# Attention scores of two heads as two 64-row tiles, and probabilities normalised on the GpSimd

## The edit

Q and k halves get two buffers each and are read in place: a unit's scores are six matmuls of 64 rows (three part products for each of two heads, the heads taking turns) in place of four of 128 rows. The product of the two low parts is no longer computed. The stacking DMAs go. The normalising moves from VectorE to the GpSimd, and the GpSimd's writes of the expert queue, eight in a row before, are put one into each of eight units.

```diff
-        nat = {m: sb(f"a_{m}_halves", [P, 2, N], F32R) for m in "qk"}
-        q_st = sb("a_q_stack", [P, 2, 2, N], F32R)
-        k_st = sb("a_k_stack", [P, 2, 2, 2, N], F32R)
+        q_nat, k_nat = (sb(f"a_{m}_halves", [P, 2, 2, N], F32R) for m in "qk")
+        nat = {"q": q_nat, "k": k_nat}
...
             def scores(b, u):
...
                 if qb == 0:
-                    pe.wait_ge(stacked[p % 2], b * (STACKS * PAIRS // 2) + STACKS * (p // 2 + 1))
-                for h in range(2):
-                    lhsT = q_st[:, p % 2, h, qb * P:(qb + 1) * P]
-                    nc.tensor.matmul(s_ps[:, u % S_RING, h, :], lhsT, k_st[:, p % 2, h, 0, :], start=True, stop=False)
-                    last = nc.tensor.matmul(s_ps[:, u % S_RING, h, :], lhsT, k_st[:, p % 2, h, 1, :], start=False, stop=True)
+                    pe.wait_ge(pj_evac, heads_split(b, p))
+                s = p % 2
+                for n, (hq, hk) in enumerate(((0, 0), (0, 1), (1, 0))):
+                    for h in range(2):
+                        rows = slice(h * DH, (h + 1) * DH)
+                        last = nc.tensor.matmul(s_ps[:, u % S_RING, h, :], q_nat[rows, s, hq, qb * P:(qb + 1) * P],
+                                                k_nat[rows, s, hk, :], start=n == 0, stop=n == 2)
                 last.then_inc(s_done, 1)
...
-            def normalise(b, u):                       # VectorE
-                dve.wait_ge(rden_ready, b * UNITS + (u + 1))
-                for h in range(2):
-                    pr = probs[:, u % P_RING, h, 0:(u % NB + 1) * P]
-                    last = nc.vector.tensor_scalar(pr, pr, rden[:, u % P_RING, h:h + 1], None, ALU.mult)
-                last.then_inc(normed, 1)
...
-                    if stack_before is not None:
-                        act.wait_ge(*stack_before)
+                    if b is not None:
+                        act.wait_ge(s_done, b * UNITS + NB * (which - 1))
...
+            def normalise(b, u):                       # GpSimd
+                pool.wait_ge(rden_ready, b * UNITS + (u + 1))
+                pool.sem_inc(turnstile, 1)
+                for h in range(2):
+                    pr = probs[:, u % P_RING, h, 0:(u % NB + 1) * P]
+                    last = nc.gpsimd.tensor_scalar(pr, pr, rden[:, u % P_RING, h:h + 1], None, ALU.mult)
+                last.then_inc(normed, 1)
...
             def batch(b, steps):                       # GpSimd
                 for u in range(steps):
+                    if has_unit(b, u + 1):
+                        normalise(b, u + 1)
+                    if has_unit(b, 0):
+                        if u == ENTER_AT - 1:
+                            copy_entries(b)
+                        if ENTER_AT <= u < ENTER_AT + PER:
+                            enter(b, u - ENTER_AT)
...
-            def stack_q(par):
-                for h in range(2):
-                    for part in range(2):
-                        sp.dma_start(raw(q_st[HALF[part], par, h, :]), raw(nat["q"][HALF[h], part, :])).then_inc(stacked[par], 16)
-            def stack_k(par):
-                for h in range(2):
-                    for to in range(2):
-                        sp.dma_start(raw(k_st[HALF[to], par, h]), raw(nat["k"][HALF[h]])).then_inc(stacked[par], 16)
```

More of the change, by code:

```diff
@@ L814, in phase_attention @@
     S_RING, P_RING = 2, 4
-    STACKS = 16 * 8
     with ExitStack() as cx:
@@ L869, in phase_attention @@
         hi_done = sem("a_hi_done")
-        stacked = [sem("a_stacked0"), sem("a_stacked1")]
         s_done = sem("a_s_done")
@@ L941, in highs_before, with heads_split @@
             return b * (2 * PAIRS) + (4 + 2 * (u // NB) + max(u % NB - 2, 0))
+        def heads_split(b, p):
+            if known(b):
+                n = b * PAIRS + p
+                return AHEAD.index(("k", n, 0)) + 1 if n < 2 else uses_before(*divmod((n - 2) * NB + 3, UNITS)) + 1
+            return uses_before(b, (p - 2) * NB + 3) + 1
         block = cx.enter_context(nc.Block())
@@ L1062, in low @@
                     return
-                hi, lo = nat[kind][:, 0, :], nat[kind][:, 1, :]
+                hi, lo = nat[kind][:, which % 2, 0, :], nat[kind][:, which % 2, 1, :]
                 dve.wait_ge(hi_done, highs + 1)
@@ L1121, in _ @@
             mask(0, 1)
-            for step in (add_eps, invert, normalise):
-                step(0, 0)
+            add_eps(0, 0)
+            invert(0, 0)
             def batch(b, steps):
@@ L1139, in batch @@
                         low(piece_at(u), highs_before(b, u))
-                    if summed:
-                        normalise(b, u + 1)
                     if qb == 3 and has_pair(b, p - 1):
@@ L1157, in split_x, with high @@
                 nc.scalar.copy(x_hi[:], x_sb[:]).then_inc(xhi_done, 1)
-            def high(piece, used, stack_before, b):
+            def high(piece, used, b):
                 kind, which, half = piece
@@ L1171, in high @@
                 else:
-                    if stack_before is not None:
-                        act.wait_ge(*stack_before)
-                    nc.scalar.activation(nat[kind][:, 0, :], pj_ps[:], ACT.Copy, scale=SCALE if kind == "q" else 1.0)\
+                    if b is not None:
+                        act.wait_ge(s_done, b * UNITS + NB * (which - 1))
+                    nc.scalar.activation(nat[kind][:, which % 2, 0, :], pj_ps[:], ACT.Copy, scale=SCALE if kind == "q" else 1.0)\
                         .then_inc(hi_done, 1)
@@ L1209, in _ @@
                     weights_high(2 if n == 0 else 3)
-                high(piece, n, (stacked[0], STACKS) if piece[1] == 1 and piece[0] in "qk" else None, None)
+                high(piece, n, None)
                 if n == FIRST_SCORES:
@@ L1222, in batch @@
                     if has_piece(b, u):
-                        high(piece_at(u), uses_before(b, u),
-                             (stacked[(p + 1) % 2], b * (STACKS * PAIRS // 2) + STACKS * ((p + 1) // 2 + 1)), b)
+                        high(piece_at(u), uses_before(b, u), b)
                     if has_unit(b, u + S_RING):
@@ L1236, in _ @@
             PER = TOP_K * NB
+            ENTER_AT = 2 * NB + 3
             entries = env.entry[:].rearrange("p (k t) o -> p k t o", k=TOP_K)
@@ L1244, in _, with copy_entries, enter @@
                 nc.gpsimd.tensor_tensor(lo, stage(n), hi.bitcast(F32), ALU.subtract).then_inc(w_ready[n], 1)
-            def enter(b):
+            def normalise(b, u):
[5 more added lines that the diff above has]
+                last.then_inc(normed, 1)
+            def copy_entries(b):
+                pool.wait_ge(scattered, b * (16 * PER))
+                pool.sem_inc(turnstile, 1)
                 nc.gpsimd.tensor_copy(entry8[:], entries[:, :, bass.ds(b * NB, NB)]).then_inc(slots_copied, 1)
                 nc.gpsimd.tensor_copy(slot8[:], slots[:, :, bass.ds(b * NB, NB)]).then_inc(slots_copied, 1)
[L1250 to L1258, removed]
+            def enter(b, n):
+                if n == 0:
+                    pool.wait_ge(slots_copied, b * 2 + 2)
+                    pool.sem_inc(turnstile, 1)
+                k, j = divmod(n, NB)
+                nc.gpsimd.indirect_dma_start(
+                    out=env.queue_dram, out_offset=bass.IndirectOffsetOnAxis(ap=slot8[:, k, j:j + 1].bitcast(U32), axis=0),
+                    in_=entry8[:, k, j, :], in_offset=None, bounds_check=env.SLOTS - 1, oob_is_err=False,
+                    compute_op=ALU.bypass).then_inc(scattered, 16)
+            normalise(0, 0)
             def add_part(b, g, half, used):
@@ L1280, in batch @@
                     kind, g, half = piece_at(u)
-                    if u == 2 * NB + 2 and has_unit(b, 0):
-                        enter(b)
-                        if not has_unit(b, UNITS):
-                            pool.sem_inc(entered, 1)
[L1285 to L1291, removed]
+                    if has_unit(b, u + 1):
[5 more added lines that the diff above has]
+                            enter(b, u - ENTER_AT)
+                        if u == ENTER_AT + PER + 2 and not has_unit(b, UNITS):
+                            pool.wait_ge(scattered, (b + 1) * (16 * PER))
+                            pool.sem_inc(entered, 1)
+                    if kind == "o" and has_piece(b, u):
+                        if g == 0 and half == 0 and has_pair(b, -1):
+                            pool.wait_ge(ao_out, b * 16)
+                            pool.sem_inc(turnstile, 1)
+                        add_part(b, g, half, uses_before(b, u))
+                    if u == 2 * NB + 1 and has_pair(b, -1):
                         add_batch(b)
@@ L1308, in one @@
                 return t[b] if isinstance(b, int) else t[bass.ds(b, 1)].rearrange("o p j d -> (o p) j d")
-            def raw(t):
-                return t.bitcast(F32)
-            HALF = (slice(0, DH), slice(DH, P))
-            def stack_q(par):
-                for h in range(2):
-                    for part in range(2):
```

(5 more changed lines are left out.)

## What the kernel has to compute

```python
xn = layernorm(x)
q, k, v = split_heads(xn @ Wq), split_heads(xn @ Wk), split_heads(xn @ Wv)   # 16 heads of 64
s = einsum('bhid,bhjd->bhij', q * 64**-0.5, k)
gm = max(s, axis=-1)
p = where(causal_mask, 0.0, exp(s - gm))
out = einsum('bhij,bhjd->bhid', p, v) / (sum(p, axis=-1) + 1e-8)
attention = out.reshape(B, N, 1024) @ Wo + bo
```

## Baseline

| what | value |
|---|---|
| time, median of 3 launches (lowest to highest) | 3045.94 us (3041.99 to 3049.96) |
| span of the profiled launch | 3044.2 us |
| TensorE busy | 2825.1 us, 93% |
| VectorE busy | 2072.7 us, 68% |
| ScalarE busy | 1682.7 us, 55% |
| GpSimd busy | 550.5 us, 18% |
| mean granted TensorE clock | 0.988 of full speed |

### Its profile

The page is one execution under the profiler, slowest core; times in us unless marked ns, Lnnn a source line. Parts: engine busy times, 40 slices in busy tenths (PEclk is TensorE's granted clock), DMA queues, the critical chain, the costliest instruction groups (busy, mean ns, idle before and its releaser), DMA issues. The chain is left out here.

```text
span 3044.2 us, 52504 instructions
## 1 busy us (share of the span) xinstructions
PE 2825.1 (93%) x17305; PEld 2318.3 (76%) x17305; DVE 2072.7 (68%) x4604; ACT 1682.7 (55%) x3921; POOL 550.5 (18%) x456
## 2 busy tenths in 40 slices
PE   6999999969999999999999999999999999789998
PEld 5888888856777777777777777777777777589997
DVE  6555555457877777787877777777777787554442
ACT  3444444336666666666666666666666666554442
POOL 3211122020102021010110111202101021223332
PEclk9999999989999999999999999999999999999999
DMA  4212222044544445454454454545445444443431
GB/s 158 69 69 76 71 79 71 29 109 99 114 103 111 111 110 118 108 112 108 109 114 107 110 113 103 116 111 110 111 103 114 108 110 109 103 117 72 111 71 20
DMA packets 162830, 301.87 MB, mean 99 GB/s; under 512 B 31279, under 2 KB 86848, under 8 KB 162702
## 3 DMA queue, kind: packets, MB, share of 16 engines
q1 hardware_dynamic: 141422, 281.62, 36.3%
q0 software_dynamic: 21280, 18.89, 4.3%
HBM read 60.23 MB, written 39.06 MB: 33 GB/s over the span
## 5 line engine op out<-in xcount | busy, mean ns | idle before, releaser
L1074 DVE TENSOR_REDUCE a_nmax<-a_s_ps 128x2 f32<-128x1024 f32 x512 | 623.0, 1217 | 220.8 <-PE a_s_ps L982 201.6
L1182 ACT ACTIVATE a_probs<-a_s_ps,a_nmax 128x128 f32<-128x128 f32 (+3 forms) x1024 | 529.6, 525 | 163.0 <-DVE a_s_ps L1082 150.9
L981 PE MATMUL a_s_ps<-a_k_stack,a_q_stack 128*128 128x512 f32 x1024 | 430.4, 420 | 135.6 <-DMA a_k_stack<-a_k_halves 103.6
L1097 DVE TENSOR_SCALAR a_probs<-a_probs,a_rden 128x128 f32<-128x128 f32 (+3 forms) x1024 | 407.4, 440 | 9.2
L982 PE MATMUL a_s_ps<-a_k_stack,a_q_stack 128*128 128x512 f32 x1024 | 404.8, 395 | 0.0
L981 PEld LDWEIGHTS a_s_ps<-a_k_stack,a_q_stack 128*128 128x128 f32 x1024 | 193.7, 189 | 268.2 <-DMA a_k_stack<-a_k_halves 103.5
L1269 POOL TENSOR_TENSOR a_ao<-a_ao,a_part 128x512 f32<-128x512 f32 x96 | 127.5, 1328 | 1333.9 <-ACT a_part L1166 1333.9
L992 PE MATMUL a_pt_ps<-ident,a_probs 128*128 128x128 f32 x2560 | 364.5, 273 | 3.0 <-ACT a_pT L1192 2.9
L992 PEld LDWEIGHTS a_pt_ps<-ident,a_probs 128*128 128x128 f32 x2560 | 311.3, 141 | 73.5 <-issue 4.7
L1192 ACT COPY a_pT<-a_pt_ps 128x256 f32<-128x256 f32 (+3 forms) x256 | 177.4, 693 | 201.8 <-PE a_pt_ps L992 201.8
L960 PE MATMUL a_pj_ps<-a_x_hi,a_w_hi 128*128 128x512 f32 x512 | 226.9, 443 | 14.6 <-DVE a_x_lo L1056 10.2
(11 more groups left out here) (163 smaller groups left out, 6730.5 us busy)
## 6 DMA issues: line engine op xcount, KB each, us to landing
a_k_stack<-a_k_halves SPq DMA_DIRECT2D x512, 256.0 KB
a_q_stack<-a_q_halves SPq DMA_DIRECT2D x512, 128.0 KB
pT<-in_L_ffn_W SPq DMA_DIRECT2D x14, 1024.0 KB, 6.5
n_x<-in_L_attn_x SPq DMA_DIRECT2D x16, 512.0 KB, 6.4
n_base<-in_L_attn_x SPq DMA_DIRECT2D x16, 512.0 KB, 4.3
xnT_dram<-n_xnT SPq DMA_DIRECT2D x16, 512.0 KB, 5.5
h_dram<-n_h SPq DMA_DIRECT2D x16, 512.0 KB, 5.1
out<-n_base SPq DMA_DIRECT2D x16, 512.0 KB, 2.9
```

The source lines that it names most:

```text
L981: nc.tensor.matmul(s_ps[:, u % S_RING, h, :], lhsT, k_st[:, p % 2, h, 0, :], start=True, stop=False)
L1074: nc.vector.tensor_reduce(nmax[:, u % P_RING, :], s_ps[:, u % S_RING], AX_X, ALU.max, negate=True)\
L1097: last = nc.vector.tensor_scalar(pr, pr, rden[:, u % P_RING, h:h + 1], None, ALU.mult)
L1182: last = nc.scalar.activation(probs[:, u % P_RING, h, 0:n], s_ps[:, u % S_RING, h, 0:n], ACT.Exp, bias=nmax[:, u % P_RING, h:h + 1], accum ...
```

## Expected

TensorE was taken to bound the attention; matmul gain (119 us) and switching (100 to 150) about cancel, leaving 102 us of wait less some 20 coming back: 3046 - 82 = 2964 us. Predicted 2965 us, range 2870 to 3070.

## Measured

New time over old: 0.9655, so faster.

The changed kernel takes 2942.76 us (median of 4 launches, 2940.45 to 2946.14) against 3047.95 for the kernel before, measured beside it: ratio 0.9655, 95% interval 0.964 to 0.967, a gain of 105 us. The profiled launch has a span of 2941.0 us, 103.2 less than before.

What follows compares the result with a forecast made beforehand.

Steps and rivals of the forecast that it cites:

- The cause of the gain: Attention stage: TensorE sets the time; its 101.9 us wait for the stacking transfer should go once halves are read directly.
- Shorter matmuls against changes of tile shape: Scores: paired row tiles gain 0.23 us a unit, 119 us in all; two shape changes cost 100 to 150 us, about cancelling.
- Some 20 us coming back as waits for the exponentials: TensorE in attention: of the 102 us wait removed, some 20 us return as waits for the exponentials.
- VectorE bounds little: Normalising moved off VectorE: it gets 407 us of work less, but does not bound, so nothing is counted.
- The GpSimd keeping up: Normalising on GpSimd: two heads under 2.7 us, 1.7 on average, in a step of about 3.9 us; should keep up.
- The other way that the prediction named: Scores' row tiles run one after the other: 240 us more, time about 3300 us; chance of slower overall 0.24.

## Afterwards

### Why the prediction came out near, with two steps right and two wrong

**The cause of the gain: right, and under-sized.** The prediction held that TensorE bounds the attention and that what counts is its wait for the transfers that stacked q and k, 101.9 us. That is the main cause. With the stacking taken out of the kernel before (later pairs then use the stacks of the first two), it took 2910.68 us in place of 3048.34, 138 us less, and TensorE's wait for the stacks fell from 101.9 to 4.5 us. With the same transfers put back beside the changed kernel, into tiles that nobody reads, the time stayed at 2943.33 (2942.76 without them): in the changed kernel this traffic costs nothing that can be measured. In the timeline of before, one pair's last stacking transfers are issued from 1502.80 us on, as soon as k is split, and the scores that need them start at 1509.69, after 0.81 us of waiting: 6.9 us ahead was not enough.

```profile
1502.80 3.14 SPq L1325 DMA_DIRECT2D a_k_stack<-a_k_halves  x4
...
1509.69 0.47 PE L981 MATMUL a_s_ps<-a_k_stack,a_q_stack 128*128 128x512 f32 x1 [0.81 <-DMA a_k_stack<-a_k_halves]
```

**Shorter matmuls against changes of tile shape: right.** The prediction took it that 64-row tiles of two heads run at once, as the trace showed for the column tiles of the values, which saves 119 us, and that two changes of shape in a unit cost 100 to 150 us. In the trace of the changed kernel the six start as three pairs, the two heads of a pair together, and half tiles against full ones, in kernels without stacks, took 2912.66 us against 2910.68 with the normalising on VectorE (there the queue writes were spread too) and 2942.76 against 2943.53 with it on the GpSimd: nothing in either.

That they cancel is a sum over two kinds of units. The traces of the first two of these kernels give, as medians from the start of the last matmul ahead of the scores to the start of the second transpose: behind a projection (252 units) six halves are 0.11 us worse than four full matmuls, 28 us in all (1.38 against 1.27 us where the projection has 512 columns, 1.27 against 1.16 where it has 256); behind a values group (252 units), which is in 64-column tiles itself, they are 0.09 us better, 23 us in all (1.37 against 1.46). Behind a projection, three steps in place of four save 0.23 us. Against this the first pair starts 0.09 us later than a full matmul would, the second pair 0.11, the transposes 0.10, and the second transpose 0.05. Two changes of shape cost 0.35 us there, more than the 0.2 to 0.3 of the prediction. Behind a values group the full matmuls pay for a change too: from their first to the first transpose it is 1.03 us and not 0.93.

The Trainium skill says in "TensorEngine Tiling (Array Packing)", section Tiling Modes, under Key Properties, that different tiles work in parallel and that a change of tiling mode drains the engine. The pairs that start together agree with the first; the tenths of a microsecond lost at each change agree with a cost of changing, but that it is a drain is not shown.

**Some 20 us coming back as waits for the exponentials: wrong, in sign.** The prediction expected TensorE, freed from one wait, to run into the next. The wait for the exponentials shrank instead: 31.7 us before, 10.8 without stacks and otherwise as before, 3.1 in the changed kernel. Moving the normalising alone, with the stacks kept, took it to 2.7, and this relief of VectorE by 407 us gained 12 us, so that VectorE bounds little, as the prediction held. In the kernel before, this wait comes behind a stop of VectorE, once in each sequence, in which it waits for nothing that the profile shows: 32.2 us over 12 sequences, and 13.8 with the stacks taken out. Why the stop is longer beside the stacking transfers wasn't tried; their traffic may have a part in it, as the transfers that nobody reads were run with the normalising on the GpSimd alone, where this stop does not show.

**The GpSimd keeping up: wrong.** The prediction bounded one head's 512-wide multiplication by the GpSimd's two-input addition of that size, 1.33 us, so two heads by 2.7 us and the average by 1.7. One 512-wide multiplication with a scalar for each partition took 1.633 us, two 3.27, and the average of all shapes was 1.12, so 2.24 in a unit. Its argument that the probabilities are wanted more than a step later holds in most units, but twice in each sequence the long pair starts late and TensorE waits: once behind the issue of the output's store, some 0.7 us, and once behind an addition to the output and a pair that had waited for VectorE, some 1.2 us; 33.5 us in all. With the multiplications cut to 256 keys this wait was 1.7 us and the kernel took 2905.44; with the normalising put back on VectorE it took 2912.66. So this half of the change costs 30 to 33 us of the 138 that the other half gains.

**Why the sum was near all the same.** The prediction took 102 less 20, 82 us; measured were 105. Taking the stacks away brought 36 us more than their own wait (some 21 of them from the exponentials, and 15 from a shorter busy time of TensorE that stays unexplained), where the prediction had 20 less, and the GpSimd took some 33 of the 138 away that it did not see. Two errors of opposite sign made the total look better than the steps: that it came so near was luck. The other way that the prediction named, row tiles running one after the other and 3300 us, did not occur.

### What to carry to other kernels

A wait for a transfer between two matmul stages on the bounding engine is worth removing at equal matmul cost, and what lies behind it may shrink too: here taking out 102 us of wait took 138 us off the time. When two changes come together, price each on its own and in the other's company: moving work off VectorE was worth 12 us while TensorE still waited for the stacks, and cost 30 once that wait was gone. Work moved to a slower engine has to fit where that engine is latest, not on average: two multiplications of 1.6 us behind a store's issue came too late for TensorE, though a unit's average was 2.2 us in steps of about 3.7; with none over 256 keys wide, nearly all were in time.

### What the runs showed of the hardware

A multiplication of one input by a scalar for each partition took the GpSimd 1633 ns for 512 columns, and (1633 - 669) / 384 = 2.5 ns for each further column, where its addition of two inputs of 512 took 1288 ns in the same kernel. One input was thus not cheaper than two. The Trainium skill gives in "GPSIMD Engine Reference", section 3.1, 2.6 cycles of 1.2 GHz for each element of a two-input addition as a floor from its two reads, and 769 ns for a tight loop of 512 elements; the multiplication here took twice that, and the measurement decides. VectorE did the same multiplication in 480 ns before. Beside the GpSimd's multiplications one of VectorE's instructions, the split of a sequence's x (1024 columns, 16 times), took 1.86 us on average in place of 1.23; why was not tried.

Matmuls of 64 rows, one on partitions 0 to 63 and one on 64 to 127, started together, and a pair's distance to the next was that of full matmuls of 512 columns, 0.23 us, but for the first (0.34). Going from 128-row projection matmuls to these and on to transposes cost about 0.35 us in all.

Some 201 MB of transfers within SBUF (281.62 less 80.23 MB of the queue), spread over the attention, cost no measurable time in the changed kernel, where no engine was held up by them (2943.33 against 2942.76 us).
